# A graph and LSTM kernel: the order of VectorE's work and the place of the writes of H in the first stage

**Trace summary.** The page is one execution under the profiler, slowest core; times in us unless marked ns, Lnnn a source line. Parts: engine busy times, 40 slices in busy tenths (PEclk is TensorE's granted clock), DMA queues, the critical chain, the costliest instruction groups (busy, mean ns, idle before and its releaser), DMA issues.

```text
span 435.6 us, 5990 instructions
## 1 busy us (share of the span) xinstructions
PE 415.8 (95%) x2001; PEld 321.0 (74%) x2001; DVE 348.2 (80%) x776; ACT 301.9 (69%) x559; POOL 87.7 (20%) x167
## 2 busy tenths in 40 slices
PE   8899999997999999999999999999979999999992
PEld 7788888875878889999997888778845664444772
DVE  2479998898878779697886666999969997688886
ACT  3377676667758667675858555655789996984587
POOL 2444300000000000000000000226657750000662
PEclk9999999999999999999999999999999999999998
DMA  6323220000000000000000000001003210000144
GB/s 197 101 96 98 74 92 5 2 0 2 0 1 2 0 2 0 0 2 1 2 0 2 0 0 2 1 24 50 25 24 99 74 50 0 0 0 2 72 148 169
DMA packets 8462, 15.41 MB, mean 35 GB/s; under 512 B 1136, under 2 KB 1776, under 8 KB 8432
## 3 DMA queue, kind: packets, MB, share of 16 engines
q1 hardware_dynamic: 7200, 12.52, 8.9%
q0 software_dynamic: 656, 2.10, 1.3%
q10 hardware_dynamic: 576, 0.41, 0.3%
HBM read 10.83 MB, written 4.19 MB: 34 GB/s over the span
## 4 chain that ended last, share of the span: by engine, by line
PE 66%; DVE 15%; ACT 14%; issue 4%; DVEq 0%; ACTq 0%; POOL 0%; POOLq 0%
PE bank L520 8%; PE bank L521 8%; PE bank L522 8%; PE bank L856 6%; PE bank L532 5%; PE bank L534 5%; PE bank L533 5%; ACT hid L913 4%; ACT x L741 3%; PE bank L870 3%; PE bank L343 2%; PE bank L860 2%; PE bank L338 2%; PE bank L332 2%; DVE p_state L454 2%
## 5 line engine op out<-in xcount | busy, mean ns | idle before, releaser
L576 ACT ACTIVATE gate<-bank,gate_bias 128x512 f32<-128x512 f32 (+1 forms) x182 | 114.5, 668 | 50.2 <-PE bank L534 50.1
L520 PE MATMUL bank<-H_hi,w_hi 128*128 128x512 f32 (+1 forms) x182 | 71.1, 391 | 3.9 <-ACT p_gate L370 1.9
L521 PE MATMUL bank<-H_lo,w_hi 128*128 128x512 f32 (+1 forms) x182 | 70.5, 387 | 0.0
L522 PE MATMUL bank<-H_hi,w_lo 128*128 128x512 f32 (+1 forms) x182 | 70.5, 387 | 0.0
L781 POOL TENSOR_TENSOR h_sum<-H_hi,H_lo 128x512 f32<-128x512 f32 x16 | 21.5, 1351 | 236.8 <-DVE H_lo L638 229.5
L606 DVE TENSOR_TENSOR cell_in<-gate,gate 128x512 f32<-128x512 f32 (+1 forms) x32 | 21.5, 671 | 35.6 <-ACT gate L576 35.6
L532 PE MATMUL bank<-state_hi,w_hi 128*128 128x512 f32 (+1 forms) x128 | 49.0, 383 | 0.0
L534 PE MATMUL bank<-state_hi,w_lo 128*128 128x512 f32 (+1 forms) x128 | 48.8, 381 | 0.0
L533 PE MATMUL bank<-state_lo,w_hi 128*128 128x512 f32 (+1 forms) x128 | 48.7, 380 | 0.0
L582 ACT ACTIVATE cell_tanh<-cell 128x512 f32<-128x512 f32 (+1 forms) x50 | 30.5, 610 | 19.5 <-DVE cell L616 17.7
L520 PEld LDWEIGHTS bank<-H_hi,w_hi 128*128 128x128 f32 x182 | 34.2, 188 | 12.0 <-ACT p_gate L370 2.3
(11 more groups left out here) (112 smaller groups left out, 842.3 us busy)
## 6 DMA issues: line engine op xcount, KB each, us to landing
xr<-in_x_dram SPq DMA_DIRECT2D x16, 256.0 KB, 2.7
out_dram<-normed SPq DMA_DIRECT2D x16, 256.0 KB, 2.0
xs<-in_x_dram SPq DMA_DIRECT2D x15, 256.0 KB, 2.8
w_nat<-in_Wih_dram POOLq DMA_DIRECT2D x4, 256.0 KB, 3.1
w_nat<-in_Whh_dram POOLq DMA_DIRECT2D x3, 256.0 KB, 3.1
xs<-in_x_dram ACTq DMA_DIRECT2D x1, 256.0 KB, 3.1
w1T<-in_W_dram POOLq DMA_DIRECT2D x1, 128.0 KB, 2.8
w2T<-in_W_dram POOLq DMA_DIRECT2D x1, 128.0 KB, 2.9
```

What stands on the lines that cost most here:

```text
L520: nc.tensor.matmul(ps, w_hi[p - 1][0][:, g, :], in_hi, start=True, stop=False)
L521: nc.tensor.matmul(ps, w_hi[p - 1][0][:, g, :], in_lo, start=False, stop=False)
L522: last = nc.tensor.matmul(ps, w_lo[p - 1][0][:, g, :], in_hi, start=False, stop=step == 0)
L576: nc.scalar.activation(gate[x][g][:, 0:n], gate_bank_of(x, g)[:, 0:n], FUNCS[g], bias=gate_bias[:, j:j + 1]).then_inc(gates_out[x], 1)
```

**Starting point.**

| | us |
|---|---|
| median of 3 runs | 438.08 (437.83 to 438.16) |
| the profiled execution | 437.69, its span 435.6 |
| PE busy | 415.8 (95%) |
| DVE busy | 348.2 (80%) |
| ACT busy | 301.9 (69%) |
| POOL busy | 87.7 (20%) |
| chain that ended last | PE 66%, DVE 15%, ACT 14%, issue 4% |

**Computes.**

```python
def _L0_gnn_ref(x, adj, Wg0, bg0, Wg1, bg1, Wih, Whh, bih, bhh):
    h = relu(einsum('ts,bsh->bth', adj, x @ Wg0 + bg0))
    h = relu(einsum('ts,bsh->bth', adj, h @ Wg1 + bg1))
    Bv, Tv, Hd = h.shape
    for p in range(1, 4 + 1):
        nw = Tv // p
        wins = h[:, :nw * p, :].reshape(Bv * nw, p, Hd)
        last = _lstm_last(Wih[p - 1], Whh[p - 1], bih[p - 1], bhh[p - 1], wins)
        idx = jnp.arange(nw) * p + (p - 1)
        h = h.at[:, idx, :].set(last.reshape(Bv, nw, Hd))
    return h

def _L1_gnn_ref(features, A, W1, b1, g1, be1, W2, b2, g2, be2):
    A_norm = A + eye(n)
    deg = sum(A_norm, axis=0) + sum(A_norm, axis=1) - diagonal(A_norm)
    A_hat = A_norm * rsqrt(deg)[:, None] * rsqrt(deg)[None, :]
    agg = einsum('nm,bmd->bnd', A_hat, features)
    ...                     # linear, batch norm, relu, linear, batch norm

x = _layernorm(x + _L0_gnn_ref(x, adj, ...))
x = _layernorm(x + _L1_gnn_ref(x, adj, ...))
```

**Modification.** The x of chunk 0 is loaded by four DMAs of one batch each, on ScalarE's queue, and each batch's matmul waits for its own; adj[0] and the vectors move to the queue of SyncE, between the x of chunks 1 and 2 and behind them. VectorE's preparation of the degrees moves from ahead of the pipeline to the end of iteration 2, and the making of a_half and a_hatT, with TensorE's turn of a_half, one iteration later. While there is no cell yet (iterations 0 to 5), VectorE does h_lo, z, pre; from then on pre, z, h_lo as before. The state of p = 1 has two buffers, and H of a chunk is written one iteration later, between h_lo and the next state. To make room, xr and hh share a region with the p = 1 gates, so the loads of xr wait for the end of the first stage.

```diff
--- before.py
+++ after.py
@@ -117,14 +117,13 @@
 
         bank = [kept.enter_context(nc.psum_tensor(f"bank{n}", [128, COLS], F32)) for n in range(8)]
 
-        GNN, LSTM_A, LSTM_B = 55 * KB, 32 * KB, 36 * KB
+        GNN, MORE, LSTM_A, LSTM_B = 55 * KB, 12 * KB, 32 * KB, 36 * KB
         gnn_start = SB_END - GNN - LSTM_A - LSTM_B
-        whole = Space(nc, SB_START, gnn_start - 8 * KB - SB_START)
+        whole = Space(nc, SB_START, gnn_start - MORE - SB_START)
         gnn1 = Space(nc, gnn_start, GNN)
         gnn2 = Space(nc, gnn_start, GNN)
-        hh_start = gnn_start - 8 * KB
-        gnn1_more = Space(nc, hh_start, 8 * KB)
-        hh_space = Space(nc, hh_start, 8 * KB)
+        gnn1_more = Space(nc, gnn_start - MORE, MORE)
+        gnn2_more = Space(nc, gnn_start - MORE, MORE)
         work_a = Space(nc, gnn_start + GNN, LSTM_A)
         work_b = Space(nc, gnn_start + GNN + LSTM_A, LSTM_B)
         hid_space = Space(nc, gnn_start + GNN, LSTM_A + LSTM_B)
@@ -157,7 +156,7 @@
         NG = len(P1_GATES)
         p1_gate = [{g: space.tile(f"p1_gate{k}{g}", [128, COLS]) for g in P1_GATES} for k, space in enumerate((gnn1, gnn1_more))]
         p1_cell, p1_cell_tanh = (gnn1.tile(n, [128, COLS]) for n in ("p1_cell", "p1_cell_tanh"))
-        p1_state = gnn1_more.tile("p1_state", [128, COLS])
+        p1_state = [gnn1_more.tile(f"p1_state{k}", [128, COLS]) for k in range(SLOTS)]
 
         w_hi, w_lo = [[] for _ in range(SKIPS)], [[] for _ in range(SKIPS)]
         for n, (p, k) in enumerate(GROUPS):
@@ -181,8 +180,8 @@
         normed = [gnn2.tile(f"normed{k}", [128, NB, D]) for k in range(RING)]
         hid = [hid_space.tile(f"hid{n}", [128, B * T]) for n in range(HALVES)]
         o_all = hid[0]
-        xr = [whole.tile(f"xr{k}", [128, NB, D]) for k in range(SLOTS)]
-        hh = [hh_space.tile(f"hh{k}", [128, HALVES, COLS]) for k in range(SLOTS)]
+        xr = [gnn2_more.tile(f"xr{k}", [128, NB, D]) for k in range(SLOTS)]
+        hh = [gnn2_more.tile(f"hh{k}", [128, HALVES, COLS]) for k in range(SLOTS)]
         agg2 = [hh[k][:, 0, :] for k in range(SLOTS)]
         st = [whole.tile(f"st{k}", [128, NB, 6]) for k in range(RING)]
         mean_var = [whole.tile(f"mean_var{k}", [128, NB, 2]) for k in range(RING)]
@@ -205,6 +204,7 @@
         row_sums_made, bias_made, degs_root_out, half_turned = (
             sem(n) for n in ("row_sums_made", "bias_made", "degs_root_out", "half_turned"))
         x_in = [sem(f"x_in{k}") for k in range(X_SLOTS)]
+        x_first_in = [sem(f"x_first_in{b}") for b in range(NB)]
         agg1_made, agg1_out = sem("agg1_made"), sem("agg1_out")
         pre1_made, pre1_out, h1_out = sem("pre1_made"), sem("pre1_out"), sem("h1_out")
         z2_made, z2_out = sem("z2_made"), sem("z2_out")
@@ -250,8 +250,10 @@
         def sp_gnn1(sp):
             sp.dma_start(adjT[:, :], adj[1]).then_inc(adjT_in, 16)
             sp.dma_start(wg0[:, :], Wg0).then_inc(wg0_in, 16)
-            for c in range(1, X_SLOTS):
-                load_x(sp, c)
+            load_x(sp, 1)
+            sp.dma_start(cols[:, :], vectors).then_inc(cols_in, 16)
+            load_x(sp, 2)
+            sp.dma_start(adj_sb[:, :], adj[0]).then_inc(adj_in, 16)
             sp.dma_start(bg1_all[:, 0, :], bg1.rearrange("(o d) -> o d", o=1).to_broadcast([128, D])).then_inc(bg1_in, 16)
             for c in range(X_SLOTS, CHUNKS):
                 sp.wait_ge(agg1_made, c - X_SLOTS + 1)
@@ -298,11 +300,11 @@
                     pe.wait_ge(wg0_in, 16)
                 if j == 1:
                     pe.wait_ge(wg1_in, 16)
-                if j == 4:
+                if j == 5:
                     pe.wait_ge(ident_made, 1)
                     pe.wait_ge(dve_prep, 7)
                     nc.tensor.transpose(bank[2][:, 0:T], a_half[:, :], ident[:, :]).then_inc(half_turned, 1)
-                if j == 5:
+                if j == CELL - 1:
                     pe.wait_ge(dve_prep, 8)
 
             pe.wait_ge(ones_made, 1)
@@ -344,9 +346,11 @@
                 c = at_chunk(j, AGG1)
                 if c is not None:
                     k = c % X_SLOTS
-                    pe.wait_ge(x_in[k], 16 * (c // X_SLOTS + 1))
+                    need(pe, x_in[k], 16 * (c // X_SLOTS + (k > 0)))
                     need(pe, agg1_out, c + 1 - SLOTS)
                     for b in range(NB):
+                        if c == 0:
+                            pe.wait_ge(x_first_in[b], 16)
                         last = nc.tensor.matmul(agg1_bank[c % SLOTS][:, b * T:(b + 1) * T], xs[k][:, b, :], adjT[:, :], start=True, stop=True)
                     last.then_inc(agg1_made, 1)
                 early(j)
@@ -356,9 +360,8 @@
                 iteration(j)
 
         def act_gnn1(act):
-            load_x(act, 0)
-            act.dma_start(adj_sb[:, :], adj[0]).then_inc(adj_in, 16)
-            act.dma_start(cols[:, :], vectors).then_inc(cols_in, 16)
+            for b in range(NB):
+                act.dma_start(xs[0][:, b, :], x_v[:, b, :]).then_inc(x_first_in[b], 16)
             act.dma_start(wg1[:, :], Wg1).then_inc(wg1_in, 16)
 
             def iteration(j):
@@ -398,24 +401,25 @@
                 dve.wait_ge(dve_prep, done[0])
 
             def early(j):
-                if j == 3:
+                if j == 2:
+                    dve.wait_ge(adj_in, 16)
+                    dve.wait_ge(adjT_in, 16)
+                    dve.wait_ge(ident_made, 1)
+                    step(nc.vector.tensor_tensor(a_norm[:, :], adj_sb[:, :], ident[:, :], ALU.add))
+                    step(nc.vector.tensor_tensor(a_normT[:, :], adjT[:, :], ident[:, :], ALU.add))
+                    step(nc.vector.tensor_tensor(a_diag[:, :], a_norm[:, :], ident[:, :], ALU.mult))
+                    nc.vector.reduce_sum(degs[:, 0:1], a_norm[:, :], AX.X)
+                    nc.vector.reduce_sum(degs[:, 2:3], a_diag[:, :], AX.X)
+                    step(nc.vector.reduce_sum(degs[:, 1:2], a_normT[:, :], AX.X))
+                    step(nc.vector.tensor_tensor(degs[:, 3:4], degs[:, 0:1], degs[:, 1:2], ALU.add))
+                    step(nc.vector.tensor_tensor(degs[:, 4:5], degs[:, 3:4], degs[:, 2:3], ALU.subtract))
+                if j == 4:
                     dve.wait_ge(degs_root_out, 1)
                     step(nc.vector.tensor_scalar(a_half[:, :], a_norm[:, :], degs[:, 5:6], None, ALU.mult))
-                if j == 4:
+                if j == 5:
                     dve.wait_ge(half_turned, 1)
                     step(nc.vector.tensor_scalar(a_hatT[:, :], bank[2][:, 0:T], degs[:, 5:6], None, ALU.mult))
 
-            dve.wait_ge(adj_in, 16)
-            dve.wait_ge(adjT_in, 16)
-            dve.wait_ge(ident_made, 1)
-            step(nc.vector.tensor_tensor(a_norm[:, :], adj_sb[:, :], ident[:, :], ALU.add))
-            step(nc.vector.tensor_tensor(a_normT[:, :], adjT[:, :], ident[:, :], ALU.add))
-            step(nc.vector.tensor_tensor(a_diag[:, :], a_norm[:, :], ident[:, :], ALU.mult))
-            nc.vector.reduce_sum(degs[:, 0:1], a_norm[:, :], AX.X)
-            nc.vector.reduce_sum(degs[:, 2:3], a_diag[:, :], AX.X)
-            step(nc.vector.reduce_sum(degs[:, 1:2], a_normT[:, :], AX.X))
-            step(nc.vector.tensor_tensor(degs[:, 3:4], degs[:, 0:1], degs[:, 1:2], ALU.add))
-            step(nc.vector.tensor_tensor(degs[:, 4:5], degs[:, 3:4], degs[:, 2:3], ALU.subtract))
             dve.wait_ge(cols_in, 16)
             nc.vector.tensor_tensor(gate_bias[:, :], cols[:, ROW_BIH:ROW_BHH], cols[:, ROW_BHH:ROW_BG0], ALU.add)
             dve.wait_ge(row_sums_made, 1)
@@ -423,41 +427,61 @@
                                     ALU.mult).then_inc(bias_made, 1)
             dve.wait_ge(bias_made, 1)
 
+            def write_state(c):
+                here = slice(c * NB, (c + 1) * NB)
+                by_time = p1_state[c % SLOTS][:, :].rearrange("p (b t) -> p t b", b=NB)
+                dve.wait_ge(p1_state_made, c + 1)
+                nc.vector.tensor_copy(H_hi[:, :, here], by_time).then_inc(p1_hi_out, 1)
+                dve.wait_ge(p1_hi_out, c + 1)
+                nc.vector.tensor_tensor(H_lo[:, :, here], by_time, H_hi[:, :, here].bitcast(F32), ALU.subtract).then_inc(p1_out, 1)
+
+            def pre(c):
+                if c is None:
+                    return
+                dve.wait_ge(pre1_made, c + 1)
+                need(dve, h1_out, c)
+                nc.vector.tensor_tensor(pre1[:, :, :], h1_bank[:, :].rearrange("p (b t) -> p b t", b=NB),
+                                        agg_bias[:, :, :].to_broadcast([128, NB, T]), ALU.add).then_inc(pre1_out, 1)
+
+            def z(c):
+                if c is None:
+                    return
+                dve.wait_ge(z2_made, c + 1)
+                if c == 0:
+                    dve.wait_ge(bg1_in, 16)
+                nc.vector.tensor_tensor(z2[:, :, :], z2_bank[:, :].rearrange("p (b t) -> p b t", b=NB),
```

(50 more changed lines are left out.)

**Estimate beforehand.** TensorE was taken to wait for VectorE in the fill and middle, VectorE to bound the drain, and TensorE to be busy nearly throughout afterwards. Savings 0.9 + 0.5 + 2.2 = 3.6 us of 438.08 gave 434.5 us, range 432.8 to 436.3.

**After the run.** Run time went down by 0.76%.

The changed kernel takes 434.88 us (median, 434.7 to 435.3) against 437.97 for the kernel before on the same chip: a ratio of 0.9924, 95% interval 0.9908 to 0.994. That is 3.1 us less, 3.3 by the ratio, where 3.6 were forecast. The profiled execution took 434.9, with a span of 433.0.

The account below looks back on a forecast made before the run.

Parts of the forecast that it names:

- the fill: Early H2 matmuls, where TensorE waits for VectorE: TensorE's order makes them 1.8 us sooner, 0.8 comes back; net 0.9 us.
- the middle: From 29.16 to 52.54 us, VectorE behind: writing H during the tanh recovers part of its 1.08 us idle, 0.5 us.
- the drain: Last chunks of p = 1, bound by VectorE: last p_cell 2.8 us sooner, VectorE's end 1.9 sooner; counted 2.2 us.
- The start: Opening matmuls into the first x chunk: TensorE has no idle time there, so x in four pieces brings 0.
- what is saved by 107 us stays saved: After the first 107 us: TensorE is busy nearly throughout what follows, so the saving should stay; no separate size.
- The way to a slower kernel: Middle: later p_state delays gates 0.8 us in each of five iterations, late turn adds 0.8: 439.5; chance of slower 0.03.

**Why the prediction came out right, and what was mis-sized.**

The prediction took 3.6 us off and the kernel lost 3.1, through the three stages that it named: the fill, in which the stages start one by one, the middle, and the drain behind the last chunks. The main cause is the write of H one chunk later, which puts it in the time in which VectorE used to wait for ScalarE's tanh. Put into the kernel before by itself it takes 438.16 to 435.99, a ratio of 0.9943 (0.9927 to 0.996), two thirds to three quarters of the measured gain. That it is the place and not the lateness was shown by writing H just as late but behind the new state: VectorE's waits for the tanh of 0.17, 0.77 and 0.77 us stayed and the ratio was 1.0001 (0.999 to 1.0013). VectorE's order in the fill brings the rest: put in by itself it takes 0.3 us by the medians and 0.6 by the ratio (0.9986, 0.9974 to 0.9998), and the changed kernel with only the write of H put back is 0.5 and 0.8 us under the kernel before.

By the lead of TensorE in the traces the stages gave 1.1, 1.0 and 1.3 us where 0.9, 0.5 and 2.2 were forecast. The mechanism was right. That the total came so near is in part luck: the drain was taken 0.9 us too large and the middle 0.5 too small.

- The start (x in four pieces) was put at 0, because TensorE goes without idle time into the first x chunk. With the changed kernel's x in one piece again the time was the same, 434.80 against 434.88. In the trace of the changed kernel the first H1 matmul waits 0.35 us for wg1, whose load is issued behind the four pieces; the prediction had no such cost. In another trace with the same loads wg1 came in time and nothing waited, so it isn't a cost of every execution.
- The fill was put at 0.9: the first two H2 matmuls at 12.3 and 16.05 instead of 12.78 and 17.81, and 0.8 given back by the later turn of a_half. (17.81 less 16.05 less 0.8 is nearer 1.0.) They start at 12.42 and 15.96; 0.74 comes back (a lead of 1.85 at the second H2, 1.11 at the third), 0.45 of it seen as a wait for a_hatT. So 1.1, and 1.3 counted from the first H1, before which the wait for wg1 lies. The mechanism is that of queues that run in order: z stood behind a pre that waited for TensorE's later matmul. The Trainium skill, PSUM — Partial Sum Buffer, section "Engine vs sequencer instructions", says of VectorE's queue that it is strict first in, first out; by that, the trace agrees: with z ahead of pre in the order, the first z starts at 10.94 instead of 12.04, where it followed pre:

```profile
11.43 0.69 DVE L436 TENSOR_TENSOR pre<-bank,agg_bias 128x512 f32<-128x512 f32 x1 [2.77 <-PE bank L343]
12.04 0.68 DVE L443 TENSOR_TENSOR z<-bank,bg_all 128x512 f32<-128x512 f32 x1
```

- The middle was put at 0.5 and gave 1.0 (the lead goes from 1.11 at 23.5 us to 2.07 at 80.8, and is all there by 58 us). The late write by itself gave 0.94 there, the order in the fill by itself 0.12, so it is the late write's. The prediction took half of VectorE's idle time of 1.08 us; the gain is nearly all of it. The four periods from 29.16 to 52.54 were 0.9 us longer than at TensorE's own pace (5.63 us a chunk), and that is what was there to gain; it was all gained. GpSimd's part in slowing VectorE stayed: in the middle single operations of VectorE still take 1.96 and 1.71 us for 1.08 and 0.69 elsewhere. The Trainium skill, SBUF — State Buffer, section "SBUF: two separate sides", says that VectorE and GpSimd share a pair of ports, which the one that starts first holds for its whole instruction while the other is blocked, and that of VectorE's operations only those in a two-port mode need it, or those with two inputs in SBUF beside a GpSimd operation that reads SBUF. The trace agrees: from 28 to 58 us the long ones are all operations with two inputs in SBUF (p_cell, p_state, H_lo) or the copy to H_hi, whose mode no trace shows, and pre, z and h_lo, which read a bank, take 0.67 to 0.69 us in every trace.
- The drain was put at 2.2 and gave 1.3 (the lead goes from 2.07 to 3.39 at cell_in, the first product of the second step of p = 2; with the late write by itself 1.27). This is the mis-sized term. The prediction had the last p_cell come 2.8 us sooner (the waits of 0.17 and 0.77 and a write of H of 1.8 before it make that), and VectorE end 1.9 us sooner. Counted from the p_cell at 82.43 (80.00 after), the last p_cell comes 1.5 us sooner: in both kernels five writes of H lie between the two, so none is taken from before it here. From the same p_cell to its first product of p = 2 at 109.17 (106.17) VectorE was idle 2.79 us before and is idle 1.27 after, but it is busy 24.90 instead of 23.95, because it has seven writes to do there and not six: the one put off since the middle is paid here. So VectorE ends 0.57 us sooner and not 1.9. TensorE's waits for h_lo and for gates in the drain fall from 2.61 us in all (0.08, 0.31, 1.87 and 0.35) to 1.42 (1.36 and 0.06), which is most of the 1.3.
- The assumption that what is saved by 107 us stays saved failed in part. Of 3.39 us at 115 us, 3.11 are left at 276 and 2.72 at 328, against the first trace of before. At 325.76 a residual of the next stage waits 0.35 us in the changed kernel, by the profile for TensorE's turn of h, whose start lies 0.86 us back there and 0.50 in the kernel before. All four traces of kernels with the new order in the fill show this wait, the four without it don't. Why is open.
- The way to a slower kernel, a later p_state that delays the gates in the middle, did not act. (Its 439.5 doesn't follow from its terms: 434.5 with 4.0 and 0.8 added is 439.3, and the 0.8 was in the fill already.) With the late write by itself p_state comes up to 2.95 us later near 34 us, and the H2 matmuls of the same stretch keep their places (0.66 behind at 29.16 and at 34.78, the offset of the start). By the kernel's waits, the gates need the state of two chunks before, and that was long there.

The fill's 1.3 us in TensorE's lead became 0.3 to 0.8 us of time. Two takers are seen: the wait of 0.35 us at the residual, and the clock. In the changed kernel with only the write of H put back, TensorE stood idle 1.90 us for the gates near 103 us, and its granted clock was 0.62 in the following 4 us; the lead fell from 1.0 to 0.12. How often this happens is not traced: 6 of 12 executions of that kernel and 8 of 12 with only the fill's order changed show a mean clock of 0.991 or 0.992, as do 11 of 40 of the kernel before, which take 439.2 us or more where its others take 438.5 or less. None of the kernels with the late write does: not the 6 executions with it alone, the 12 with H written behind the state, or the 4 of the changed kernel (0.994 to 0.996). Whether it is the same event each time, and whether the late write avoids it by a shorter wait of TensorE in the drain (1.36 us), was not tested. The length of that wait doesn't decide alone: in the second trace of the kernel before it was 1.96 us, and the granted clock stayed at 1.00.

**What to carry to other kernels.**

When one in-order engine has slack in a loop only where it waits for another's answer, put the work that nobody waits for just ahead of that answer's consumer; here the same work put off by the same distance but behind the consumer was worth nothing. Count what is put off into the tail: it leaves the steady part and comes back in the drain, so the two gains aren't added. And in the fill, where stages start one by one, order an engine's work by when its producer delivers, not by the age of the stage.

**What the runs showed of the hardware.**

- The pace of TensorE's first matmuls differs from one execution to the next: sixteen 128x128 fp32 matmuls took 2.06 us in one trace of the kernel before and 2.46 in another, and 1.96 to 2.82 over all eight traces. It shifts all that follows, by 0.5 us between the two traces of one kernel. It is the clock. The opening matmuls came every 0.21 us, those of the same shape later every 0.11, the lower level against the upper, and the stretch for which the trace holds a granted clock of 1.00 begins at 4.42 us where the sixteen took 1.96, at 4.83 (2.06), 5.80 (2.34), 5.94 (2.46), 5.99 (2.43), 6.08 (2.48), 6.30 (2.59) and 6.80 (2.82). The column of the clock reads 1.00 ahead of that as well, since it counts time without a record as full speed. The Trainium skill, TensorE: Matmul & The Clock Gate, section "Part 1: The HAM clock gate (the "warmup" mystery)", says that the point at which the clock rises differs from run to run; by that, the trace agrees. Before stages of two traces are compared, the offset at the first stage has to be taken off.
- An idle time of 1.90 us in an otherwise busy TensorE was followed by a granted clock of 0.62 over 4 us, which cost about 0.9 us of lead; idle times of 1.87 us and of 1.96 at the same place in the two traces of the kernel before were not (1.00). So the length of the idle time alone doesn't decide; what else does, no run here shows.
- Beside GpSimd's split of weights single VectorE operations took up to 1.96 us for 1.08 (H_lo), 1.79 for 0.69 (p_state) and 1.69 for 0.7 (the copy to H_hi), while those that read a bank kept their 0.69.
